# A two-layer graph network with a routed FFN on one core: one-hots stored in column pairs, counts laid by ScalarE alone in layer two, front work spread over its chunks

## The diff under test

It acts on four places. The one-hots lie as pairs of columns, so that neighbours of one column are 4 bytes apart and not 8. In layer two all five blocks of a tile's counts are cast by ScalarE; in layer one the split stays three to two. Slot keys are computed on VectorE and not on GpSimd; the keys are turned from chunk 10 on, one bank per chunk, and the first tile's counts are built from chunk 12 on. The scalar that says whether all edges fit is read early, and the first `apply` steps of a layer wait for their own rows and not for all.

```diff
-KEYS_AT, BUILD_AT = 14, 19
+KEYS_AT, BUILD_AT = 10, 12
+ACT_BLOCKS = ((0, 2, 4), (0, 1, 2, 3, 4))
+DVE_BLOCKS = ((1, 3), ())
+def act_laid(layer, tile):
+    return 3 * DENSE * layer + len(ACT_BLOCKS[layer]) * tile
+def front_pairs(c):
+    return max(0, PAIRS * (c - BUILD_AT - 1) // (CHUNKS - BUILD_AT - 1))
+def front_quads(c):
+    return max(0, (QUADS + QUADS_AHEAD) * (c - BUILD_AT) // (CHUNKS - BUILD_AT))
...
-        LO_ = gnn_as("low_hot", (QUADS_AHEAD, 128, QUAD), F16, QUADS_AHEAD * 128 * QUAD // 2)
+        LO_ = gnn_as("low_hot", (QUADS_AHEAD, QUAD // 2, 128, 2), F16, QUADS_AHEAD * 128 * QUAD // 2)
-        MV_ = nc.alloc_sbuf_tensor_at("window_hot", [128, QUADS_AHEAD, KEYS, QUAD], F16, offset=STAGE_AT)
+        MV_ = nc.alloc_sbuf_tensor_at("window_hot", [128, QUADS_AHEAD, QUAD // 2, KEYS, 2], F16, offset=STAGE_AT)
...
 # TensorE, build_pair
-                                         LO_[:, quad % QUADS_AHEAD, :, first + w], MV_[:, quad % QUADS_AHEAD, :, first + w],
+                                         LO_[:, quad % QUADS_AHEAD, first // 2, :, w], MV_[:, quad % QUADS_AHEAD, first // 2, :, w],
...
 # TensorE, front
             for c in range(CHUNKS):
+                first_product(c, c % 2)
                 if c == KEYS_AT:
-                    turn_keys()
-                first_product(c, c % 2)
...
+                    count_inside()
+                if 0 <= c - KEYS_AT < KEY_BANKS:
+                    turn_keys(c - KEYS_AT)
...
+                for pair in range(front_pairs(c), front_pairs(c + 1)):
+                    build_pair(pair)
...
 # TensorE, layers
-                if layer == 0:
-                    pe.wait_ge(h0_ready, CHUNKS)
-                else:
-                    pe.wait_ge(h1_ready, CHUNKS)
+                rows_ready = h1_ready if layer else h0_ready
...
-                start, stop = any_edges(pe)
...
+                    if i == 0 and h % 2 == 0:
+                        pe.wait_ge(rows_ready, h // 2 + 1)
...
 # VectorE
+            def slot_keys():
+                dve.wait_ge(edge_rows_in, 16 * 3 * SIDES)
+                d, s, rel, inside = [side[:, slt, :] for side in (DF, SF, RELF, INSIDE)]
+                link(v.tensor_copy(d, DROW[:, slt, :]), v.tensor_copy(s, SROW[:, slt, :]))
...
...
-                v.tensor_tensor(MV_[:, quad % QUADS_AHEAD, :, 0:wide],
-                                KEYC[:, tile, at:at + wide].unsqueeze(1).to_broadcast([128, KEYS, wide]),
-                                IOTAK[:, :, 0:wide], ALU.is_equal).then_inc(windows_hot, 1)
+                n, r = wide // 2, quad % QUADS_AHEAD
+                lows, keys = [side[:, tile, at:at + wide].rearrange("p (a b) -> p a b", b=2).unsqueeze(2)
+                              for side in (LOC, KEYC)]
...
+                v.tensor_tensor(MV_[:, r, 0:n, :, :], keys.to_broadcast([128, n, KEYS, 2]),
+                                IOTAK[:, :, :].unsqueeze(1).to_broadcast([128, n, KEYS, 2]), ALU.is_equal)\
+                    .then_inc(windows_hot, 1)
...
+            slot_keys()
             for c in range(CHUNKS):
```

More of the change, by code:

```diff
@@ L95, in blocks_applied, with dve_laid @@
     return layer * (1 + BLOCKS * DENSE) + 1 + (BLOCKS * (tile - 1) + b + 1 if tile else 0)
+ACT_BLOCKS = ((0, 2, 4), (0, 1, 2, 3, 4))
+DVE_BLOCKS = ((1, 3), ())
+def act_laid(layer, tile):
+    return 3 * DENSE * layer + len(ACT_BLOCKS[layer]) * tile
+def dve_laid(layer, tile):
+    return 2 * DENSE * layer + len(DVE_BLOCKS[layer]) * tile
+def front_pairs(c):
+    return max(0, PAIRS * (c - BUILD_AT - 1) // (CHUNKS - BUILD_AT - 1))
+def front_quads(c):
+    return max(0, (QUADS + QUADS_AHEAD) * (c - BUILD_AT) // (CHUNKS - BUILD_AT))
 def quads_built(pairs):
@@ L197, in build @@
                                           offset=E_AT + 4 * (W_AT + i * STAGED_WORDS)) for i in range(2)]
-        IOTAL = gnn_as("iota_low", (128, QUAD), F16, 64 * QUAD)
+        IOTAL = gnn_as("iota_low", (128, 2), F16, 128)
         IOTAN = gnn(NODE + 1)[:, 0:NODE]
@@ L291, in build @@
         assert nc.sbuf_base == STAGE_AT + 32 * D and 2 * QUADS_AHEAD * QUAD * KEYS <= 32 * D
-        MV_ = nc.alloc_sbuf_tensor_at("window_hot", [128, QUADS_AHEAD, KEYS, QUAD], F16, offset=STAGE_AT)
+        MV_ = nc.alloc_sbuf_tensor_at("window_hot", [128, QUADS_AHEAD, QUAD // 2, KEYS, 2], F16, offset=STAGE_AT)
         RESTAGED = (nc.alloc_sbuf_tensor_at("restaged_counts", [128, TILES, NODE], U8, offset=STAGE_AT), STAGED[0])
-        IOTAK = sb("IOTAK", [128, KEYS, QUAD], F16)
+        IOTAK = sb("IOTAK", [128, KEYS, 2], F16)
         ROWS = sb("ROWS", [NODE, 2, D])
@@ L496, in load_counts @@
                     if tile >= 2:
-                        sp.wait_ge(laid_act, 3 * (DENSE + tile - 1))
-                        sp.wait_ge(laid_dve, 2 * (DENSE + tile - 1))
+                        sp.wait_ge(laid_act, act_laid(1, tile - 1))
                     sp.dma_start(RESTAGED[tile % 2][:, :, :].rearrange("p h d -> p (h d)"), kept_counts[tile])\
@@ L516, in _ @@
                     sp.wait_ge(z_out[side], 16 * TILES_OF[side] * (layer + 1))
-                sp.wait_ge(laid_act, 3 * DENSE * (layer + 1))
-                sp.wait_ge(laid_dve, 2 * DENSE * (layer + 1))
+                sp.wait_ge(laid_act, act_laid(layer, DENSE))
+                sp.wait_ge(laid_dve, dve_laid(layer, DENSE))
                 for i in range(2):
@@ L613, in _ @@
             p_ = nc.gpsimd
-            win, slt = slice(0, DENSE_BATCHES), slice(DENSE_BATCHES, SIDES)
+            win = slice(0, DENSE_BATCHES)
             HI, KEYROW = HIGH, DF[:, win, :]
-            link(p_.tensor_copy(DF, DROW), p_.tensor_copy(SF, SROW))
-            link(p_.tensor_tensor(RELF, DF, BOUND.unsqueeze(2).to_broadcast([128, SIDES, 128]), ALU.subtract))
+            link(p_.tensor_copy(DF[:, win, :], DROW[:, win, :]), p_.tensor_copy(SF[:, win, :], SROW[:, win, :]))
+            link(p_.tensor_tensor(RELF[:, win, :], DF[:, win, :],
+                                  BOUND[:, win].unsqueeze(2).to_broadcast([128, DENSE_BATCHES, 128]), ALU.subtract))
             link(p_.tensor_scalar(INSIDE[:, win, :], RELF[:, win, :], 0.0, float(WIN - 1), ALU.max, ALU.min),
-                 p_.tensor_scalar(INSIDE[:, slt, :], RELF[:, slt, :], 0.0, float(NODE - 1), ALU.max, ALU.min),
                  p_.tensor_scalar(HI, SF[:, win, :], 1.0 / NODE, 0.5 / NODE - 0.5, ALU.mult, ALU.add))
-            link(p_.tensor_tensor(RELF, RELF, INSIDE, ALU.subtract),
+            link(p_.tensor_tensor(RELF[:, win, :], RELF[:, win, :], INSIDE[:, win, :], ALU.subtract),
                  p_.tensor_scalar(HI, HI, ROUND, None, ALU.add))
             link(p_.tensor_scalar(HI, HI, ROUND, None, ALU.subtract),
-                 p_.tensor_scalar(RELF, RELF, 0.0, None, ALU.is_equal))
-            link(p_.tensor_scalar(KEYROW, HI, float(WIN), 1.0, ALU.mult, ALU.add),
-                 p_.tensor_scalar(INSIDE[:, slt, :], INSIDE[:, slt, :], 1.0, None, ALU.add))
+                 p_.tensor_scalar(RELF[:, win, :], RELF[:, win, :], 0.0, None, ALU.is_equal))
+            link(p_.tensor_scalar(KEYROW, HI, float(WIN), 1.0, ALU.mult, ALU.add))
             link(p_.tensor_tensor(KEYROW, KEYROW, INSIDE[:, win, :], ALU.add),
@@ L629, in _ @@
             link(p_.tensor_tensor(KEYROW, KEYROW, RELF[:, win, :], ALU.mult),
-                 p_.tensor_tensor(INSIDE[:, slt, :], INSIDE[:, slt, :], RELF[:, slt, :], ALU.mult),
                  p_.tensor_tensor(SF[:, win, :], SF[:, win, :], HI, ALU.add))
@@ L635, in _ @@
             pool.wait_ge(good_ready, 1)
+            start, stop = any_edges(pool)
+            pool.wait_ge(columns_ready, 4 * KEY_BANKS)
             for layer in range(2):
                 pool.wait_ge(stored[layer], 32 * CHUNKS)
-                start, stop = any_edges(pool)
                 with pool.If(start < stop):
@@ L819, in keep_counts @@
                 if p == 0 and tile >= 2:
-                    act.wait_ge(laid_act, 3 * (tile - 1))
-                    act.wait_ge(laid_dve, 2 * (tile - 1))
+                    act.wait_ge(laid_act, act_laid(0, tile - 1))
+                    act.wait_ge(laid_dve, dve_laid(0, tile - 1))
                     act.wait_ge(staged_moved[tile % 2], 16 * (tile // 2))
@@ L834, in _ @@
                     keep_h0(c - 1, (c - 1) % 2)
[L835 to L840, removed]
+                if 0 <= c - 1 - KEYS_AT < KEY_BANKS:
+                    keep_columns(c - 1 - KEYS_AT)
+                for pair in range(front_pairs(c - 1), front_pairs(c)):
+                    keep_counts(pair)
+            for pair in range(front_pairs(CHUNKS - 1), PAIRS):
+                keep_counts(pair)
             def fill_slots(start, count):
@@ L874, in _ @@
                     act.wait_ge(relu_ready, KD * CHUNKS)
-                for b in (0, 2, 4):
+                for b in ACT_BLOCKS[layer]:
                     lay_counts(0, b)
@@ L889, in _ @@
                             fill_slots(i * SLOT_BLOCKS // DENSE, (i + 1) * SLOT_BLOCKS // DENSE - i * SLOT_BLOCKS // DENSE)
```

(92 more changed lines are left out.)

## What the kernel has to compute

```python
x, src, dst                      # x: 6250 x 256; 106250 edges, sorted by dst, a loop at every node
def gin_conv(h, W1, b1, gamma, beta, W2, b2):
    agg = segment_sum(h[src], dst)            # sum of the rows of all neighbours
    h = relu(batchnorm((h + agg) @ W1 + b1, gamma, beta))
    return relu(h @ W2 + b2)
h = batchnorm(layernorm(x), g0, b0)
h = relu(gin_conv(h, W1a, b1a, g1, bt1, W1b, b1b))
h = relu(gin_conv(h, W2a, b2a, g2, bt2, W2b, b2b))
x = x + h
x = x + ffn(layernorm(x))        # a shared expert and 2 of 8 routed experts, hidden size 1024
```

## Where the time went without the edit

| what | before |
|---|---|
| median of 3 runs | 2537.79 us (2537.44 to 2539.13) |
| profiled execution, its time and its span | 2535.48 us, 2533.5 us |
| busy PE, VectorE, ScalarE, GpSimd | 2316.5, 1300.1, 1161.8, 1152.8 us |
| chain that ended last, by engine | PE 75%, DMA 7%, VectorE 5%, issue 4%, GpSimd 4%, ScalarE 2% |
| layer one's products, first to last | 170 to 793 us |
| layer two's products begin | 899.5 us |

### Its profile

The page is one execution under the profiler, slowest core; times in us unless marked ns, Lnnn a source line. Parts: engine busy times, 40 slices in busy tenths (PEclk is TensorE's granted clock), DMA queues, the critical chain, the costliest instruction groups (busy, mean ns, idle before and its releaser), DMA issues.

```text
span 2533.5 us, 40736 instructions
## 1 busy us (share of the span) xinstructions
PE 2316.5 (91%) x13600; PEld 1969.1 (78%) x13601; DVE 1300.1 (51%) x3004; ACT 1161.8 (46%) x2104; POOL 1152.8 (46%) x1011
## 2 busy tenths in 40 slices
PE   1779999999998999999998787887999999999997
PEld 1556666666666877777776587887999999999997
DVE  7466666666653434444443826555345455554443
ACT  3755555555552432323222363444544555445443
POOL 2715666656662057777774205675002332223222
PEclk9989999999999999999999958998999999999999
DMA  6456777777777478888886702332022343333222
GB/s 132 130 169 213 227 231 223 228 231 223 231 228 254 151 244 263 265 266 268 262 269 205 194 0 74 90 90 56 20 77 44 75 92 62 75 80 75 46 42 38
DMA packets 188519, 389.21 MB, mean 154 GB/s; under 512 B 30893, under 2 KB 114655, under 8 KB 187528
## 3 DMA queue, kind: packets, MB, share of 16 engines
q0 software_dynamic: 86560, 219.08, 32.2%
q1 hardware_dynamic: 75478, 137.24, 17.2%
q10 hardware_dynamic: 26386, 31.68, 3.9%
HBM read 276.40 MB, written 111.41 MB: 153 GB/s over the span
## 4 chain that ended last, share of the span: by engine, by line
PE 75%; DMA 7%; DVE 5%; issue 4%; POOL 4%; ACT 2%; SPq 1%; DVEq 1%; ACTq 0%; PEldq 0%; POOLq 0%
PE PS L1113 23%; PE PS L1302 12%; PE PS L1288 10%; PE PS L1051 7%; PE PS L1129 6%; PE PS L1248 4%; DMA gathered_parts<-table,gnn 3%; PE PS L1233 3%; POOL gathered_parts L658 3%; PE PS L1061 2%; PE PS L1167 2%; PE PS L1176 2%; DMA X<-in_x 2%; PE PS L1210 1%; POOL slots L707 1%
## 5 line engine op out<-in xcount | busy, mean ns | idle before, releaser
L658 POOL DMA_INDIRECT gathered_parts<-table,gnn x720 | 737.7, 1025 | 515.9 <-issue 346.5
L1113 PE MATMUL PS<-parts,counts 125*125 125x512 f32 x3000 | 944.3, 418 | 10.5 <-ACT counts L859 10.5
L1113 PEld LDWEIGHTS PS<-parts,counts 125*125 125x125 f32 x3000 | 571.5, 192 | 141.2 <-issue 6.3
L1541 DVE TENSOR_SCALAR slot_hot<-gnn 128x125 fp32r<-128x125 f32 x720 | 217.3, 304 | 380.1 <-PE PS L1129 376.1
L734 POOL DMA_INDIRECT out<-H,TOKEN x104 | 182.6, 1756 | 454.4 <-DVE TOKEN L1797 421.5
L826 ACT CAST staged_counts<-PS 128x500 uint8<-128x500 f32 (+1 forms) x390 | 241.2, 623 | 249.4 <-PE PS L1051 244.2
L1302 PE MATMUL PS<-weight,slot_gelu_parts 128*128 128x256 f32 x2496 | 311.9, 285 | 7.4 <-DVE slot_gelu_parts L1779 7.4
L1129 PE MATMUL PS<-gathered_parts,slot_hot 128*125 128x512 f32 x720 | 305.0, 424 | 13.5 <-DMA gathered_parts<-table,gnn 13.3
L975 ACT ACTIVATE FT<-PS,B 128x256 f32<-128x256 f32 x416 | 174.1, 472 | 300.6 <-PE PS L1288 292.3
L1302 PEld LDWEIGHTS PS<-weight,slot_gelu_parts 128*128 128x128 f32 x2496 | 302.2, 190 | 9.3 <-DVE slot_gelu_parts L1779 9.3
L1288 PE MATMUL PS<-slot_feat_parts,weight 128*128 128x256 f32 x2496 | 308.2, 283 | 0.5 <-issue 0.3
(11 more groups left out here) (227 smaller groups left out, 2536.1 us busy)
## 6 DMA issues: line engine op xcount, KB each, us to landing
kept_counts<-staged_counts SPq DMA_DIRECT2D x30, 781.2 KB, 5.0
table<-parts SPq DMA_DIRECT2D x50, 448.0 KB
slots<-gnn ACTq DMA_DIRECT2D x54, 265.0 KB, 4.9
H<-slots SPq DMA_DIRECT2D x51, 265.0 KB, 2.8
z<-gnn SPq DMA_DIRECT2D x100, 125.0 KB, 4.5
restaged_counts<-kept_counts SPq DMA_DIRECT2D x15, 781.2 KB, 6.7
staged_counts<-kept_counts SPq DMA_DIRECT2D x15, 781.2 KB, 6.4
gathered_parts<-table,gnn POOLq DMA_INDIRECT x720, 4.2
```

What stands on the lines that cost most here:

```text
L658: nc.gpsimd.indirect_dma_start(out=GATHERED[:, q % RING, s % PER, :].bitcast(F32), out_offset=None, in_=tables[layer], in_offset=bass.Indi ...
L1113: t = nc.tensor.matmul(sum_psum[0][i % 2], A32[0:NODE, h, :], H2[0:NODE, h, :], start=h == 0, stop=False)
L1541: v.tensor_scalar(HOT[:, n % HOTS, 0:NODE], IOTAN, DREL[:, s:s + 1], None, ALU.is_equal)\
```

## On the chip

New time over old: 0.9575, so faster.

The changed kernel takes 2429.3 us (2423.19 to 2435.54, 4 runs) against 2537.61 us: ratio 0.9575, 95% interval 0.9547 to 0.9603.

The account below looks back on a forecast made before the run. TensorE was taken to bound layer one, with VectorE and ScalarE about half busy there. Savings of 72 (builds), 16 (front) and 3 us (layer starts) sum to 91, giving 2447 us, range 2425 to 2480.

Parts of the forecast that it names:

- Builds at half pace: Layer one's count builds: with columns 4 bytes apart each falls from 0.225 to 0.125 us, 72 us over 725 builds.
- VectorE's one-hots at the old pace: One-hots in layer one: VectorE's 1000-value operation, 0.675 us, is not slowed by runs of two values instead of four.
- The danger named: Layer one: runs of two halve VectorE's one-hot pace, about 200 us more, kernel about 2560 us; chance of slower 0.04.
- The front: Stage before layer one's products: work spread out, bound by TensorE or VectorE; layer one starts at about 154, 16 us earlier.
- Early reading of the scalar and waits by row: Start of each layer: the early token and waits by row save 1 to 3 us; 3 in the sum.
- Layer two: Layer two's products: TensorE is full and casts already hidden, so casts by ScalarE alone bring nothing.

## Afterwards

### Why the prediction was right, and where it missed

The main cause is the distance between the streamed columns of the count builds. With both one-hots stored as pairs in the kernel before and nothing else changed, the time fell from 2538.18 to 2458.39 us, 79.8 of the 108 us of the whole change.

- **Builds at half pace: right.** The forecast took 0.225 us for a build with columns 8 bytes apart and 0.125 for columns 4 bytes apart, and 72 us for 725 builds. The repeat of the pattern shows 0.23 and 0.12 us; layer one's products shortened by 75.7 us, 0.104 per build. With only the 250 streamed columns paired, and the weights left at 8 bytes, the kernel took 2464.3 us, so it is the moving operand that sets the pace. The Trainium skill, "Advanced Engine Details and Errata", section "Memory Cachelines", says that at least two hits on a 16-byte line are needed to hide the access time. At 8 bytes apart a line holds two columns, and yet the builds ran at half pace; the measurement decides: here 8 bytes were too far and 4 were not.
- **VectorE's one-hots at the old pace: right.** The danger named was that runs of two values instead of four would halve VectorE's pace. The operation on 1000 values took 675 ns before and after. The 2560 us given for this danger do not follow from the rows: VectorE was busy for 374 of layer one's 624 us, and 200 us more make 574, so a time above that of the kernel before does not come out of them. No run had VectorE at half pace.
- **The front: right in kind, 2 us too much.** Forecast were 16 us; layer one's first product came 13.8 us earlier (156.4 after 170.2). TensorE's chunks now set the pace, as said, up to a last wait of 2.35 us for VectorE. The slot keys held VectorE for 8.6 us, not 5, but cost TensorE only 2.24 us of waiting. No run had the front alone, but the three kernels with its changes began layer one at 154.4 to 156.7 us, and the three without at 168.6 to 170.5.
- **Early reading of the scalar and waits by row: about right, not isolated.** Forecast were 1 to 3 us at each layer's start, 3 in the sum. TensorE's wait for its first product fell from 4.59 to 2.35 us in layer one, which is part of the front's 13.8 us, and from 5.90 to 1.90 in layer two, where the gap between the layers shrank by 3.6 us. With the pairs alone the two waits were 5.36 and 5.68 us, so the pairs do not shorten them; no run had these parts alone.
- **Layer two: wrong.** The step was "In layer two TensorE is full with casts hidden already, so casts by ScalarE alone bring nothing". TensorE was not full: it waited 13.3 us for gathers there. Its products took 465.6 us after 479.4. With VectorE's casts put back into the changed kernel, the time rose from 2429.3 to 2444.37 us, layer two to 480.4 and the waits for gathers from 6.5 to 17.4. With ScalarE laying all the counts and the same casts done on VectorE into memory that nobody reads, the three were 2442.51, 482.0 and 16.9 us. So the casts cost through GpSimd and not through a wait for the counts: a gather took 949 ns in the mean without them, 992 and 999 with them. GpSimd was as close to the bound as TensorE there. One gather of 995 ns and about 0.3 us up to the next make 1.3 us, 466 us for 360, beside 479 us of layer. With the casts that nobody reads, gathers that met no cast kept 0.95 us; of the 82 that met one, 58 were longer, up to 1.61 us, and ended 0.12 or 0.81 to 0.82 us after it. The Trainium skill, "SBUF — State Buffer", section "SBUF: two separate sides", says that GpSimd can't write descriptors while VectorE runs an operation that takes the port they share; the trace agrees with a gather of 1.26 us over a cast where its neighbours took 0.95. That it is this port, and not another tie of the two engines, no run here separates. Not all of the 13.8 us is the casts': 2.5 us lie in the layer's first 45 products, whose granted clock was 0.50 for 5.5 us before, behind a wait of 5.90 us, and 1.00 after.

The forecast of 91 us fell short of the 108 mostly by layer two's 14 us.

### What to carry to other kernels

Where a matmul's columns lie apart, compare its distance to the next matmul with that of one whose columns lie close; half pace shows in the repeat of a pattern, and an interleave of two kept VectorE's pace here (675 ns for 1000 values) and gave TensorE its pace back. And an operation that is hidden for the engine it feeds can still be paid for elsewhere: before calling it free, look in the timeline at what GpSimd's gathers do while it runs.

### What the runs showed of the hardware that was not expected

Columns of fp16 that lie 8 bytes apart stream at about half the pace (0.23 us for 250), and 4 bytes apart at nearly the pace of adjacent fp32 (0.12 us), while a weight load of 128 such columns only changed from 123 to 100 ns, and leaving it at 123 ns kept 73.9 of the 79.8 us. A cast of 1250 values from bytes to fp32 on VectorE, 0.80 us long, lengthened a gather that it met on GpSimd from 0.95 us to as much as 1.61, and such a gather ended a fixed 0.12 or 0.81 to 0.82 us after the cast; met in its last 0.4 us, it kept its 0.95 us. With 60 such casts 360 gathers took 15.5 to 18 us longer (992 and 999 ns less 949 ns).
